# A graph kernel on one core: where the edge fields, the row stores and the last strip's normalisation stand in the order

**Profile.** The page is one execution under the profiler, slowest core; times in us unless marked ns, Lnnn a source line. Parts: engine busy times, 40 slices in busy tenths (PEclk is TensorE's granted clock), DMA queues, the critical chain, the costliest instruction groups (busy, mean ns, idle before and its releaser), DMA issues.

```text
span 2248.0 us, 33511 instructions
## 1 busy us (share of the span) xinstructions
PE 2115.8 (94%) x13610; PEld 1326.1 (59%) x13610; DVE 841.2 (37%) x1638; ACT 505.2 (22%) x639; POOL 1329.0 (59%) x1285
## 2 busy tenths in 40 slices
PE   5699999999999999999999999999989999799994
PEld 2566666666666566666666665666655555455552
DVE  6787877543334322233122332333442101102133
ACT  4455655411112111122111221222321001000000
POOL 2077775037776177770777716777303777647774
PEclk8799999999999999999999999999999999899997
DMA  4354455365555555545556455665545665667763
GB/s 131 109 161 143 135 172 153 94 218 177 173 184 135 179 187 180 188 126 175 181 184 191 137 175 164 201 187 164 147 151 173 217 218 168 199 206 237 247 203 75
DMA packets 208285, 384.70 MB, mean 171 GB/s; under 512 B 33071, under 2 KB 146093, under 8 KB 207998
## 3 DMA queue, kind: packets, MB, share of 16 engines
q1 hardware_dynamic: 103606, 250.13, 33.9%
q0 software_dynamic: 41040, 84.20, 14.2%
q10 hardware_dynamic: 63480, 48.15, 6.9%
HBM read 314.93 MB, written 67.44 MB: 170 GB/s over the span
## 4 chain that ended last, share of the span: by engine, by line
PE 79%; DVE 7%; POOL 5%; issue 3%; DMA 3%; ACT 1%; ACTq 0%; POOLq 0%; DVEq 0%
PE banks L1458 49%; PE banks L1481 7%; POOL scratch L539 5%; PE banks L1565 4%; PE banks L1566 4%; PE banks L1567 4%; PE banks L1558 3%; PE banks L1559 3%; PE banks L1425 2%; PE banks L1598 2%; DMA scratch<-m_rows,idxT 2%; DVE arena L959 1%; PE banks L1648 1%; PE banks L1641 1%; DVE scratch L1035 1%
## 5 line engine op out<-in xcount | busy, mean ns | idle before, releaser
L539 POOL DMA_INDIRECT scratch<-m_rows,idxT x1260 | 1311.7, 1041 | 857.9 <-issue 470.5
L1458 PE MATMUL banks<-ring,arena 128*128 128x448 fp8e3 (+1 forms) x3234 | 639.9, 356 | 8.0 <-DVE gate_in L1111 8.0
L1458 PE MATMUL banks<-ring,parts 128*128 128x448 fp8e3 (+1 forms) x3234 | 640.4, 356 | 2.4 <-ACT arena L740 2.1
L1458 PEld LDWEIGHTS banks<-ring,arena 128*128 128x128 f16 x3234 | 312.0, 98 | 303.0 <-issue 20.8
L1458 PEld LDWEIGHTS banks<-ring,parts 128*128 128x128 f16 x3234 | 312.3, 98 | 296.8 <-issue 14.9
L1481 PE MATMUL banks<-ring,parts 128*128 128x448 fp8e3 (+1 forms) x1078 | 234.3, 357 | 2.1 <-DVE parts L1011 2.1
L1558 PE MATMUL banks<-scratch 128*128 128x128 fp8e3 x1260 | 170.4, 221 | 33.5 <-DMA scratch<-m_rows,idxT 32.2
L593 ACT ACTIVATE ring<-banks 128x1000 int16<-128x1000 f32 x132 | 167.3, 1304 | 84.3 <-PE banks L1425 66.4
L1559 PE MATMUL banks<-scratch 128*128 128x128 fp8e3 x1260 | 170.5, 221 | 0.0
L638 ACT ACTIVATE arena<-banks,c_gate 128x448 f32<-128x448 f32 x70 | 44.3, 633 | 533.2 <-PE banks L1567 533.2
L1558 PEld LDWEIGHTS banks<-scratch 128*128 128x128 f16 x1260 | 123.1, 98 | 57.0 <-DMA scratch<-m_rows,idxT 36.9
(11 more groups left out here) (234 smaller groups left out, 1920.9 us busy)
## 6 DMA issues: line engine op xcount, KB each, us to landing
ring<-pair_counts SPq DMA_DIRECT2D x120, 896.0 KB, 4.7
ring<-pair_counts SPq DMA_DIRECT2D x90, 672.0 KB, 4.3
pair_counts<-ring SPq DMA_DIRECT2D x10, 2800.0 KB, 11.1
scratch<-m_rows,idxT POOLq DMA_INDIRECT x1260
scratch<-edge_hot SPq DMA_DIRECT2D x60, 288.0 KB, 5.2
m_rows<-parts ACTq DMA_DIRECT2D x28, 448.0 KB
ring<-pair_counts SPq DMA_DIRECT2D x24, 512.0 KB, 4.5
m_rows<-arena ACTq DMA_DIRECT2D x21, 448.0 KB
```

The lines of the kernel that those rows point to most:

```text
L539: pool.indirect_dma_start(edge_rows[:, n % SLOTS, :], None, rows_d[layer % 2], bass.IndirectOffsetOnAxis(ap=idxT[:, i:i + 1], axis=0), bou ...
L1458: return pe.matmul(psA[:, b, 0:width], m_rows[layer % 2][:, t, part, :], pair[:, b * H:b * H + width, r], start=t == part == 0, stop=t == ...
```

**Starting point.**

- time, median of 3 runs: 2248.8 us (2248.38 to 2249.41)
- profiled execution: 2249.61 us, its span 2248.0 us
- TensorE busy: 2115.8 us, 94%
- GpSimd busy: 1329.0 us, 59%, of it 1311.7 in the 1260 gathers
- VectorE, ScalarE busy: 841.2 us (37%), 505.2 us (22%)
- chain that ended last: TensorE 79%, VectorE 7%, GpSimd 5%, DMA 3%, issue 3%
- granted TensorE clock, mean: 0.976

**Task.**

```python
h = relu(x @ enc_w1.T + enc_b1) @ enc_w2.T + enc_b2
for w in conv_w:                                   # 5 steps of a GRU
    m = h @ w
    agg = segment_sum(m[src], dst)                 # over the edges
    h = gru(agg, h)
x1 = layernorm(x + sigmoid(relu(relu(h) @ dec_w1.T + dec_b1) @ dec_w2.T + dec_b2))
def layer(h, W, b):                                # mean over the incoming edges
    return relu((h + segment_sum(h[src], dst) / max(degree, 1)) @ W + b)
out = layernorm(x1 + layer(layer(x1, W1, b1), W2, b2))
```

**Patch.**

- The fields of the gathered chunks (chunk_fields on VectorE, their transposition on TensorE, the copies of idxT and dstT) leave the stage ahead of layer 0 and stand in pieces 1 and 3 of its first unit. The first marks (edge_onehot) move from pieces 2 and 4 to 5 and 6, and m0 starts one batch earlier.
- The rows of layer 0 are stored by DMAs issued from SyncE, ahead of the first store of the table, instead of from ScalarE between its evictions.
- The last tile has 16 chunks instead of 18, so that a layer has 178.
- In the decoder (layer 4) the stage dec2 is split: the residual and normalisation become dec2n, the rows' store x1r. For strip 4, dec2n now stands in the next unit, behind the sums of strip 6.
- Strip 6 of the next layer (mean1) has its hidden product in piece 0 and its rows (y) in piece 1, instead of 1 and 2.

```diff
...
 THIRDS = ((0, 4), (4, 8), (8, 10))
-FIELDS2, MIDS, POWERS, COLUMNS2, M0_AT, M0_LAG, M0_KEPT = 0, 1, 2, 2, 4, 2, 5
+MIDS, POWERS, M0_AT, M0_LAG = 2, 1, 3, 2
+FIELDS2, COLUMNS2 = (0, 1), (0, 3)
 FAST_LOADS = 18
...
 GT, NCH = len(GTILES), 18
+CHUNKS = GT * NCH - 2
+CHUNK_ROWS = (TPS * NCH, CHUNKS - TPS * NCH)
 SLOTS = 24
...
     "gru": {n: at(n - 1, sums=0, gates0=0, gates1=1, rows=4) for n in range(1, 4)},
-    "decode": {n: at(n - 1, sums=0, gates0=0, gates1=1, dec1=3, dec2=4, x1T=6) for n in range(1, 4)},
+    "decode": {n: at(n - 1, sums=0, gates0=0, gates1=1, dec1=3, dec2=4, dec2n=4, x1r=6, x1T=6) for n in range(1, 4)},
     "mean1": {n: at(n - 1, sums=0, hid=1, y=3) for n in range(1, 4)},
...
                      5: at(4, sums=0, gates0=0, gates1=1, rows=4), 0: at(6, sums=0, gates0=0, gates1=1, rows=2)})
-PLANS["decode"].update({4: at(3, sums=0, gates0=0, gates1=1, dec1=2, dec2=2, x1T=4) + at(5, sums=4, gates0=5, gates1=6),
-                        5: at(4, sums=0) + at(5, dec1=0, dec2=1) + at(4, gates0=2, gates1=3) + at(5, x1T=4) + at(4, dec1=5, dec2=6),
-                        0: at(6, sums=0) + at(4, x1T=1) + at(6, gates0=1, gates1=2, dec1=3, dec2=4, x1T=6)})
+PLANS["decode"].update({4: at(3, sums=0, gates0=0, gates1=1, dec1=2, dec2=2, dec2n=2, x1r=4, x1T=4) + at(5, sums=4, gates0=5, gates1=6),
+                        5: at(4, sums=0) + at(5, dec1=0, dec2=1, dec2n=1) + at(4, gates0=2, gates1=3) + at(5, x1r=4, x1T=4) + at(4, dec1=5, dec2=6),
+                        0: at(6, sums=0) + at(4, dec2n=0, x1r=1, x1T=1) + at(6, gates0=1, gates1=2, dec1=3, dec2=4, dec2n=4, x1r=6, x1T=6)})
 PLANS["mean1"].update({4: at(3, sums=0, hid=1, y=2) + at(5, sums=3, hid=4, y=5),
-                       5: at(4, sums=0, hid=1, y=3), 0: at(6, sums=0, hid=1, y=2)})
+                       5: at(4, sums=0, hid=1, y=3), 0: at(6, sums=0, hid=0, y=1)})
 PLANS["mean2"].update({4: at(3, sums=0, mean=1) + at(5, sums=3, mean=4), 5: at(4, sums=0, mean=2)})
...
     pace = GATHER_US if layer else FIRST_GATHER_US
-    clock, begun, issued, used, plan = 0.0, 20.0 if layer == 0 else None, [], [], {}
+    clock, begun, issued, used, plan = 0.0, 24.0 if layer == 0 else None, [], [], {}
     for n in range(units(layer)):
...
             chunks = []
-            while begun is not None and len(used) < GT * NCH:
+            while begun is not None and len(used) < CHUNKS:
                 i = len(used)
...
     before, after = due(layer, n, c)
-    return [i // NCH for i in before + after if i % NCH == NCH - 1]
+    return [i // NCH for i in before + after if i % NCH == NCH - 1 or i == CHUNKS - 1]
+
+
+def used_by(layer, j):
+    return layer * CHUNKS + min((j + 1) * NCH, CHUNKS)
 
...
                     if 0 < to < 7:
-                        hot_load(to, tile, (layer * GT + j + 1) * NCH)
-
+                        hot_load(to, tile, used_by(layer, j))
+
+            for t in range(STRIPS):
+                of = m_rows[0][:, t * TPS:(t + 1) * TPS, :, :].rearrange("p t h f -> p t (h f)")
+                to = rows_d[0][row_tiles(t), :].rearrange("(t p) x -> p t x", p=P)
+                sp.wait_ge(s["m0_lo"], t + 1)
+                sp.dma_start(to, of).then_inc(s["rows_out"], 16)
             half_store(0)
...
             pool.wait_ge(s["pad_out"], 16)
-            for i, r in enumerate((TPS * NCH, (GT - TPS) * NCH)):
+            for i, r in enumerate(CHUNK_ROWS):
                 pool.indirect_dma_start(near2[0:r, i * P:(i + 1) * P], None, keys_d.rearrange("(a b) -> a b", b=1),
...
                 pool.wait_ge(s["rows_out"], 16 * STRIPS * (layer + 1))
-                for i in range(GT * NCH):
-                    n = layer * GT * NCH + i
+                for i in range(CHUNKS):
+                    n = layer * CHUNKS + i
                     if n >= SLOTS and n % 2 == 0:
...
             def rows_store(count, strip, layer):
-                act.wait_ge(s["m0_lo"] if layer == 0 else s["lo_set"], count)
+                act.wait_ge(s["lo_set"], count)
                 of = m_rows[layer % 2][:, strip * TPS:(strip + 1) * TPS, :, :].rearrange("p t h f -> p t (h f)")
...
                     m0_high(n - M0_AT)
-                if n >= M0_AT + M0_KEPT:
-                    rows_store(n - M0_AT - M0_KEPT + 1, n - M0_AT - M0_KEPT, 0)
-                if n == COLUMNS2:
-                    act.wait_ge(s["cols2_ps"], 1)
-                    act.activation(dstT[:, :], banks[:, 7, 0:GT * NCH], ACT.Copy).then_inc(s["idx_set"], 1)
-            for t in range(BUILT[0] - M0_AT - M0_KEPT, STRIPS):
-                rows_store(t + 1, t, 0)
 
...
                         continue
-                    act.wait_ge(s["edge_used"], (layer * GT + j + 1) * NCH)
+                    act.wait_ge(s["edge_used"], used_by(layer, j))
                     if 0 < layer < 6:
...
                     act.activation(x1_s, x1_s, ACT.Sigmoid).then_inc(s["sig_set"], 1)
+                if stage == "dec2n":
                     deviation(i)
-                if stage == "x1T":
+                if stage == "x1r":
                     high(q, layer, strip, s["x1_set"], i + 1, x1_s, X1_SCALE)
...
                         x_load(TURN[i + 1])
+                if stage == "x1T":
                     act.wait_ge(s["x1T_ps_set"], i + 1)
...
                                 evict(batch)
+                        if layer == 0 and (n, c) == COLUMNS2:
+                            act.wait_ge(s["cols2_ps"], 1)
+                            act.activation(dstT[:, 0:CHUNKS], banks[:, 7, 0:CHUNKS], ACT.Copy).then_inc(s["idx_set"], 1)
                     if layer == 4 and n == 0:
...
                 dve.wait_ge(s["starts_in"], 16 * GT)
-                for i, r in enumerate((TPS * NCH, (GT - TPS) * NCH)):
+                for i, r in enumerate(CHUNK_ROWS):
                     my.did(dve.tensor_scalar(chunk_i[0:r, i:i + 1], chunk_at[0:r, i:i + 1], row128[0:r, 0:1], None, ALU.add))
...
                 dve.wait_ge(near2_in, 32)
-                for i, r in enumerate((TPS * NCH, (GT - TPS) * NCH)):
+                for i, r in enumerate(CHUNK_ROWS):
                     c = slice(i * P, (i + 1) * P)
...
                     m0_low(n - M0_AT - M0_LAG)
-                if n == FIELDS2:
-                    chunk_fields()
-                if n == COLUMNS2 + 1:
-                    dve.wait_ge(s["cols2_ps"], 1)
-                    dve.tensor_copy(idxT[:, :], banks[:, 6, 0:GT * NCH]).then_inc(s["idx_set"], 1)
 
...
                     dve.wait_ge(edge_hot_out[j % 2], 16 * (j // 2))
-                dve.tensor_tensor(edge_hot[:, j % 2, :].rearrange("p (k d) -> p k d", d=P),
-                                  dstT[:, j * NCH:(j + 1) * NCH].unsqueeze(2).broadcast_to((P, NCH, P)),
-                                  iota_h[:, :, 0].unsqueeze(1).broadcast_to((P, NCH, P)), ALU.is_equal).then_inc(s["edge_set"], 1)
+                m = min(NCH, CHUNKS - j * NCH)
+                dve.tensor_tensor(edge_hot[:, j % 2, 0:m * P].rearrange("p (k d) -> p k d", d=P),
+                                  dstT[:, j * NCH:j * NCH + m].unsqueeze(2).broadcast_to((P, m, P)),
+                                  iota_h[:, :, 0].unsqueeze(1).broadcast_to((P, m, P)), ALU.is_equal).then_inc(s["edge_set"], 1)
 
...
                 m0_low(t)
-            dve.wait_ge(s["m0_lo"], STRIPS)
-            clear_rows()
 
...
                     clear_rows()
+                if stage == "dec2n":
                     dve.wait_ge(s["sig_set"], i + 1)
...
                         dve.memset(rows3(x_s)[:, TPS - 1, :], 0.0).then_inc(s["tail_set"], 1)
-                if stage == "x1T":
+                if stage == "x1r":
                     low(q, layer, strip, x1_s, X1_SCALE)
...
                         hot(n)
-                    if u == 0 and c in (2, 4):
-                        edge_onehot(c // 2 - 1)
+                    if (u, c) == FIELDS2:
+                        chunk_fields()
                     if u == 0 and c == 3:
                         h_low(0)
+                    if (u, c) == COLUMNS2:
+                        dve.wait_ge(s["cols2_ps"], 1)
+                        dve.tensor_copy(idxT[:, 0:CHUNKS], banks[:, 6, 0:CHUNKS]).then_inc(s["idx_set"], 1)
+                        dve.wait_ge(s["idx_set"], 2)
+                        clear_rows()
+                    if u == 0 and c > 4:
+                        edge_onehot(c - 5)
                     for j in tile_ends(0, u, c):
...
                 if t == 0:
-                    pe.wait_ge(s["idx_set"], 2)
                     pe.wait_ge(s["scales_set"], 1)
...
                     m0(n - M0_AT)
-                if n == COLUMNS2:
-                    pe.wait_ge(s["norm_set"], 1)
-                    pe.wait_ge(s["bits2_set"], 2 * len(THIRDS) + 1)
-                    for i, r in enumerate((TPS * NCH, (GT - TPS) * NCH)):
-                        o = i * TPS * NCH
```

(16 more changed lines are left out.)

**Forecast.** TensorE was taken to bound layers 0 to 4 and the gathers layers 5 and 6. The terms 6 + 1 + 5 + 4 + 5.4 + 1 = 22 us gave 2226 us, range 2217 to 2236.

**Effect.** Run time went down by 0.97%.

| | before | changed |
|---|---|---|
| time, median | 2248.6 us (2247.98 to 2249.41) | 2226.5 us (2225.67 to 2228.96) |
| ratio, 95% interval | | 0.9903 (0.9886 to 0.9921) |
| profiled execution, its span | 2249.61 us, 2248.0 us | 2228.96 us, 2227.0 us |
| TensorE busy | 2115.8 us | 2112.3 us |
| TensorE waits for gathered rows | 32.2 us, 22 times | 21.2 us, 13 times |

The kernel is faster by 1.0%. Of the 21.0 us that the profiled span is shorter, TensorE has only 3.5 us less to do; the rest is waiting that it no longer does.

What follows compares the result with a forecast made beforehand.

Steps and rivals of the forecast that it cites:

- What bounds which stage: Layers 0 to 4: TensorE bounds, an earlier start is passed on; layers 5 and 6: gathers, one every 1.33 us.
- The feared slower kernel: First unit: chunk fields starve the table's batches and delay layer 0's gathers, some 10 us; 2255 us, slower given 0.03.
- Two gathers less a layer: 2.7 us less in layer 5 and 2.7 in layer 6; their products elsewhere about 1 us.
- The sums ahead of the normalisation: Layer 4 to 5: of TensorE's 8.0 us wait for sums behind a normalisation, 5 us come back.
- The rows one piece earlier: Layer 5 to 6: last gathers start 4 us earlier, though the hidden product waits openly for VectorE.
- The first stage: Dense products start 6 us earlier; in the first unit fields return but ScalarE's 3.1 us wait goes, together 1 us.

**Why the time was forecast right, and which of its terms were not.**

**The main cause.** The change took 22 us off (2248.6 to 2226.5 us) by four parts that meet at one place, the start of the last layers' gathers. In layers 5 and 6 GpSimd issues a gather every 1.33 us without a pause, from the moment the layer's rows are in HBM to the end of the layer, and TensorE waits for the last ones. The first gather of layer 6 came 17.7 us earlier and the last 19.4 us earlier, and the span ended 21.0 us earlier. With one part put back the kernel was slower than the changed one by 10 us (180 chunks; 2236.7 us), 7 us (first stage and row stores; 2233.9), 6 us (normalisation ahead of the sums; 2232.7) and 4.5 us (rows one piece later; 2229.8), each from its ratio to the kernel before against the mean of the two runs of the changed kernel (0.9903, 0.9905). The first two are clear of the spread. For the last two the intervals overlap with the changed kernel's, and their size rests on the traces: 3 and 5 us at their own places. At the last product the four traces lie 8.8, 6.4, 3.2 and 2.9 us behind the mean of the two of the changed kernel, 21.2 us together (from unrounded times), where the whole lead is 21.4 us. By the times the four costs add up to 28 us, more than the 22, and the two traces of the changed kernel differ by 2.0 us there: each size is good to some 2 us at best.

**The sum: its closeness is partly luck.** 22 us were forecast and 22 came, but the term for the order of sums and normalisation was about 2 us too large, that for the two gathers 1 to 4 us too small, and they made up for each other.

**What bounds which stage: right.** The forecast said that TensorE's lead is passed on through layers 0 to 4 and that gathers end layers 5 and 6. The lead at the end of layer 0, 2.6 us, was still there in layer 4 (4.5 us), and layer 6's lead at the first gather (17.7 us) was there at the last (19.4 us). The feared slower kernel, at 2255 us because the chunk fields starve the table's batches and delay layer 0's gathers, didn't come: the fields cost TensorE one wait of 2.85 us, and the first gather of layer 0 started at 113.6 us instead of 112.5.

**Two gathers less a layer: too small.** The forecast counted 5.4 us in layers 5 and 6 and 1 us elsewhere. The two stretches of gathers were shorter by 2.5 and 1.6 us, 4.1 together, but with 180 chunks put back the kernel lost 10 us by its time and 7.8 to 9.8 us at the last product (against the two traces of the changed kernel). The surplus lay at three places: 1.9 us at the start of layer 5's gathers, 1.6 us between layers 5 and 6, 0.9 us behind the last gather. At the first, one of the sixteen parts of the rows' store landed at 6.5 to 6.7 us instead of by 5.1 us, in just the two traces in which an instruction load of 16 KB fell into the store; that the load caused it is likely but wasn't tested alone. At the second, 1.0 us is the hidden product at a lower granted clock (0.51 against 0.61). The last gather of layer 6 took 0.9 us longer to reach its products, and why is open. For layers 5 and 6 the forecast had priced the gathers' issues alone.

**The sums ahead of the normalisation: too large, the term that failed most clearly.** The forecast gave back 5 of TensorE's 8.0 us. The wait did fall by 5.0 us, to 2.96. But the same move delayed the normalised rows, whose transposition is copied by ScalarE only after it has issued four DMAs, and TensorE's next wait, for that copy, grew from 1.21 to 3.67 us. So 2.6 us of waiting were won and not 5. With the normalisation alone put back ahead of the sums, layer 5's first gather came 2.8 us later, counted from the last product ahead of the place. The forecast looked at the wait that went and not at the next one on the same engine.

**The rows one piece earlier: near.** 4 us were forecast; from layer 5's last gather to layer 6's first the changed kernel took 28.4 us, and 33.6 us with the two stages put back, so 5.2 us. TensorE's open wait for the sums (3.3 us) was seen beforehand; it is contained in the 28.4 us.

**The first stage: the size was near, the way was not.** The forecast had 6 us at the first dense product and 1 us in the unit behind. That product started 3.5 to 5.2 us earlier in the profiled executions that have the new stage, and the lead grew to 6.9 to 7.9 us in the first unit, as the wait for ScalarE (3.1 us) went and the fields cost 2.85 us. Then 3 to 4 us were lost in the next unit but one: the plan of layer 0's gathers starts later, the first gathered tile ends in another piece, and VectorE makes 2.55 us of marks ahead of a batch that TensorE needs. No term of the forecast had this. With the marks behind the unit's batches the lead there stayed 6.8 us; 5.1 us of it were left at the end of layer 0, and the kernel took 2224.7 us against 2228.0 beside it (the intervals overlap). What the first stage is worth at the end, 5.4 and 7.4 us by the traces (against the two of the changed kernel) and 7 by the times, came near the forecast 7 partly by luck: the kernel with the old stage did worse after its wait for ScalarE (6 us with the lower clock behind it) than the single profile of before shows (3 us), by one trace of each.

On the row stores: the Trainium skill, DMA: Bandwidth & Descriptors, section "Issuing engines are not separate DMA queues", says that issuing from several engines only saves the sequencer's time, which is usually small beside the transfer. Here it was not small on ScalarE: its last four stores, close behind each other, were issued in 1.1, 1.4, 4.3 and 4.6 us and held it for 11.5 us, while TensorE waited for an eviction. Issued from SyncE as each strip became ready, 1.6 to 2.4 us apart, the seven took 0.36 to 0.39 us each. The first store on ScalarE took 0.39 us too, so the length goes with how close the stores stand and not only with the engine; no run separates the two.

**What to carry to other kernels.**

When work is put ahead of something on an engine, follow the thing that was passed over to its next reader: here half of what one wait of TensorE gave back (5.0 us) returned in TensorE's next wait (2.5 us), for a copy that ScalarE makes behind its DMA issues. A lead that is won early is worth what is left of it at the first stage that is paced by something else, so compare the start of the same instruction at several places of both traces, not only the waits. Issue a store where no work of another engine waits behind it, and as soon as its rows are ready: four close together on ScalarE held it for 11.5 us, seven spaced out on SyncE took 2.6 us of issue. And a static plan that is shifted by a constant moves side work (here marks on VectorE) to other places of the order: read where that lands.

**What the runs showed of the hardware.**

After a wait of the same length (3.08 and 3.07 us) and in the same order of instructions, 130 products took 19.0 us at a mean granted clock of 0.92 in the profiled execution of the kernel before and 21.9 us at 0.77 in that of the changed kernel with its old first stage: what a wait costs TensorE is not the wait alone, and one profile doesn't fix it within 3 us. The level was the lower of the two (1.2 GHz of 2.4) for part of the stretch. In the same way the products of layer 5's first gates ran slower in the changed kernel's profile (0.58 us each at first, against 0.37 us later on; a mean granted clock of 0.68 over the eighteen), behind a wait of 3.67 us. The Trainium skill, TensorE: Matmul & The Clock Gate, section "HAM oscillation — how this bites in real kernels", describes a wait that sends TensorE back to its cold level, and these traces agree as far as that goes.

A store of rows of one layer lands in sixteen parts, and the gathers that read it wait for the slowest. Ahead of layer 5, one part came 1.5 to 1.7 us behind the other fifteen in the two traces in which a 16 KB instruction load ran into the store, and at most 0.1 us behind in the six in which the load began after it.
